# A Mamba block with a gated FFN in eight chunks: small TensorE tasks moved behind other FFN blocks, one normalisation moved up on ScalarE

## The diff under test

Only the order of tasks changes; no instruction is added or dropped. On TensorE (keys are part and place: k = 0 to 7 is behind a gate/up block, 8 to 15 behind a down block, -1 ahead of the part), the transposes for the first normalisation of chunk i+1 go from ahead of the FFN to behind its first gate/up block, and the projections in, x and dt go back by one or two places. The two gate projections go from among gate/up blocks into the downs of parts 1 and 2, and their silus on ScalarE into parts 2 and 3. On ScalarE the first normalisation of chunk i+2 goes from the end of the boundary to behind its first exponentials. On VectorE the mean of the second normalisation is made one step earlier in its scan unit.

```diff
@@ TensorE, body(i)
+                if i > 1:
+                    tasks[0, 1] = lambda: ffn_tail(i - 2)
                 if pre:
-                    tasks[0, -1] = lambda: pre_turn(i + 1, misc_pre(i, 0))
-                if i > 1:
-                    tasks[0, 0] = lambda: ffn_tail(i - 2)
-                if pre:
-                    tasks[0, 1] = lambda: in_proj(i + 1, misc_pre(i, 1), 0)
+                    tasks[0, 0] = lambda: pre_turn(i + 1, misc_pre(i, 0))
+                    tasks[0, 2] = lambda: in_proj(i + 1, misc_pre(i, 1), 0)
                     tasks[0, 7] = lambda: in_proj(i + 1, misc_pre(i, 2), 1)
-                    tasks[1, 0] = lambda: x_proj(i + 1, misc_pre(i, 3))
-                    tasks[1, 3] = lambda: dt_proj(i + 1, misc_pre(i, 4), 0)
-                    tasks[1, 5] = lambda: dt_proj(i + 1, misc_pre(i, 5), 1)
-                tasks[1, 7] = lambda: in_proj(i, misc_post(i, 0), 2)
-                tasks[2, 1] = lambda: in_proj(i, misc_post(i, 1), 3)
+                    tasks[1, 2] = lambda: x_proj(i + 1, misc_pre(i, 3))
+                    tasks[1, 4] = lambda: dt_proj(i + 1, misc_pre(i, 4), 0)
+                    tasks[1, 6] = lambda: dt_proj(i + 1, misc_pre(i, 5), 1)
+                tasks[1, 12] = lambda: in_proj(i, misc_post(i, 0), 2)
+                tasks[2, 12] = lambda: in_proj(i, misc_post(i, 1), 3)
                 tasks[3, 7] = lambda: out_proj(i, misc_post(i, 2))
-                tasks[3, 14] = lambda: post_turn(i, misc_post(i, 3))
+                tasks[3, 13] = lambda: post_turn(i, misc_post(i, 3))
@@ ScalarE, boundary(i)
                 if i < NC - 1:
                     exps(i + 1, 4, 4)
-                post_rstd(i)
+                if i < NC - 2:
+                    apply(0, i + 2)
                 if i < NC - 1:
                     exps(i + 1, 5, 5)
+                post_rstd(i)
                 apply(1, i)
                 if i < NC - 1:
                     exps(i + 1, 6, 6)
                 post_h(i, misc_post(i, 3))
                 if i < NC - 1:
                     exps(i + 1, 7, 7)
-                if i < NC - 2:
-                    apply(0, i + 2)
@@ ScalarE, body(i)
                     if part == 0 and pre:
-                        behind[-1] = lambda: pre_h(i + 1, misc_pre(i, 0))
-                        behind[1] = lambda: take_xs(i + 1, misc_pre(i, 1), 0)
+                        behind[0] = lambda: pre_h(i + 1, misc_pre(i, 0))
+                        behind[2] = lambda: take_xs(i + 1, misc_pre(i, 1), 0)
                         behind[6] = lambda: silu_xc(i + 1, 0)
                         behind[7] = lambda: take_xs(i + 1, misc_pre(i, 2), 1)
                     if part == 1 and pre:
-                        behind[-1] = lambda: silu_xc(i + 1, 1)
-                        behind[2] = lambda: take_xdbl(i + 1, misc_pre(i, 3))
-                        behind[4] = lambda: take_z(i + 1, misc_pre(i, 4), 0)
-                        behind[6] = lambda: take_z(i + 1, misc_pre(i, 5), 1)
-                    if part == 1:
-                        behind[7] = lambda: silu_gate(i, misc_post(i, 0), 0)
+                        behind[0] = lambda: silu_xc(i + 1, 1)
+                        behind[3] = lambda: take_xdbl(i + 1, misc_pre(i, 3))
+                        behind[5] = lambda: take_z(i + 1, misc_pre(i, 4), 0)
+                        behind[7] = lambda: take_z(i + 1, misc_pre(i, 5), 1)
                     if part == 2:
-                        behind[2] = lambda: silu_gate(i, misc_post(i, 1), 1)
+                        behind[1] = lambda: silu_gate(i, misc_post(i, 0), 0)
+                    if part == 3:
+                        behind[1] = lambda: silu_gate(i, misc_post(i, 1), 1)
@@ VectorE, body(i)
                 if pre:
-                    unit(i + 1, 3, (), [lambda: post_mean(i)])
+                    unit(i + 1, 3, [lambda: post_mean(i)])
```

## The computation

```python
# mod: six modulation vectors from L0_c (sa, ca, ga, sb, cb, gb); x is (2, 2048, 128)
h = _layernorm(x) * (1 + ca) + sa
# state-space part
xr = einsum('blh,eh->ble', h, W_in); xs, res = xr[..., :256], xr[..., 256:]
xc = silu(causal_conv4(xs) + conv_b)
x_dbl = einsum('bld,ed->ble', xc, W_x)            # dt (64), B (16), C (16)
delta = softplus(einsum('blr,dr->bld', dt, W_dt) + b_dt)
# h_t = exp(delta*A) * h_{t-1} + delta*xc*B ;  y_t = sum_n h_t*C   (256 channels x 16 states)
x = x + ga * einsum('bld,hd->blh', y * silu(res), W_out)
# feed-forward part: 8 experts, all of them for all tokens, FFN 512
h = _layernorm(x) * (1 + cb) + sb
x = x + gb * sum_e((silu(h @ Wg[e]) * (h @ Wu[e])) @ Wd[e])
```

## The kernel as it stood

| | |
|---|---|
| time, median of 3 (lowest to highest) | 943.9 us (942.19 to 944.9) |
| profiled execution: time, span | 944.68 us, 942.9 us |
| TensorE matmul busy | 761.1 us (81%) |
| VectorE busy | 765.0 us (81%) |
| GpSimd busy | 666.5 us (71%) |
| ScalarE busy | 573.6 us (61%) |
| mean granted TensorE clock | 0.926 of full |
| one scan exponential on ScalarE (L567, two for a unit) | 714 ns |

### One profiled run, no edit

The page is one execution under the profiler, slowest core; times in us unless marked ns, Lnnn a source line. Parts: engine busy times, 40 slices in busy tenths (PEclk is TensorE's granted clock), DMA queues, the critical chain, the costliest instruction groups (busy, mean ns, idle before and its releaser), DMA issues.

```text
span 942.9 us, 8843 instructions
## 1 busy us (share of the span) xinstructions
PE 761.1 (81%) x2512; PEld 464.3 (49%) x2512; DVE 765.0 (81%) x1044; ACT 573.6 (61%) x1023; POOL 666.5 (71%) x430
## 2 busy tenths in 40 slices
PE   4167538898779878898779878898779989997998
PEld 2022125455445545555445545555445555564786
DVE  5997887989687888789687888789687989985664
ACT  3544756676766756666766656666767656533554
POOL 4564665899777995699767995699767997994000
PEclk9587778899999999999989999999989999997999
DMA  8333231222041212222042213122142224200000
GB/s 332 148 112 113 82 121 52 105 91 102 26 154 70 101 68 111 67 92 101 33 146 70 101 67 112 67 93 101 34 145 71 88 67 134 67 1 1 11 1 12
DMA packets 24129, 81.80 MB, mean 87 GB/s; under 512 B 3152, under 2 KB 3472, under 8 KB 23440
## 3 DMA queue, kind: packets, MB, share of 16 engines
q1 hardware_dynamic: 24080, 81.23, 24.3%
HBM read 78.60 MB, written 2.62 MB: 86 GB/s over the span
## 4 chain that ended last, share of the span: by engine, by line
PE 30%; DVE 25%; issue 21%; ACT 20%; POOL 3%; DMA 1%; DVEq 0%; SPq 0%; ACTq 0%; POOLq 0%
ACT ring L567 7%; PE gu L352 7%; DVE ring L781 6%; DVE p_tile L788 6%; DVE dbu L771 6%; PE gu L353 6%; PE gu L354 6%; POOL p_tile L1017 3%; ACT L675 3%; PE misc L307 2%; ACT tok_z L476 2%; PE misc L314 2%; PE acc L359 1%; PE misc L322 1%; DVE gu_hi L859 1%
## 5 line engine op out<-in xcount | busy, mean ns | idle before, releaser
L1017 POOL TENSOR_TENSOR hc<-ring,c_tile 128x1024 f32<-128x1024 f32 x112 | 266.8, 2382 | 118.3 <-DVE ring L781 110.0
L781 DVE TENSOR_TENSOR_SCAN ring<-ring,carry,dbu 128x512 f32<-128x512 f32 x256 | 327.2, 1278 | 20.0 <-ACT ring L567 6.7
L586 ACT ACTIVATE p_tile<-gu 128x512 f32<-128x512 f32 x256 | 151.7, 598 | 228.2 <-PE gu L354 223.8
L352 PE MATMUL gu<-h_hi,gu_hi 128*128 128x512 f32 x512 | 238.7, 466 | 39.5 <-ACT p_tile L586 19.4
L788 DVE TENSOR_TENSOR p_tile<-gu,p_tile 128x512 f32<-128x512 f32 x256 | 173.4, 678 | 98.4 <-PE gu L354 50.8
L354 PE MATMUL gu<-h_hi,gu_lo 128*128 128x512 f32 x512 | 206.4, 403 | 0.0
L353 PE MATMUL gu<-h_lo,gu_hi 128*128 128x512 f32 x512 | 206.2, 403 | 0.0
L359 PE MATMUL acc<-p_tile,wd 128*128 128x512 f32 x448 | 199.8, 596 | 0.0
L771 DVE TENSOR_TENSOR dbu<-b_tile,du 128x512 f32<-128x512 f32 x256 | 176.2, 688 | 10.5 <-ACT du L532 3.5
L567 ACT ACTIVATE ring<-delta,a_neg 128x512 f32<-128x512 f32 x256 | 170.1, 714 | 13.5 <-issue 9.6
L352 PEld LDWEIGHTS gu<-h_hi,gu_hi 128*128 128x128 f32 x512 | 100.4, 196 | 118.0 <-DVE p_tile L788 50.5
(11 more groups left out here) (114 smaller groups left out, 712.1 us busy)
## 6 DMA issues: line engine op xcount, KB each, us to landing
b_tile<-bc_rows SPq DMA_DIRECT2D x64, 512.0 KB, 3.6
c_tile<-bc_rows SPq DMA_DIRECT2D x64, 512.0 KB, 3.7
ring<-in_w_gu SPq DMA_DIRECT2D x4, 1024.0 KB, 8.9
tok_z<-in_x SPq DMA_DIRECT2D x8, 256.0 KB, 4.1
x<-in_x SPq DMA_DIRECT2D x8, 256.0 KB, 2.7
wd<-in_w_d SPq DMA_DIRECT2D x1, 2048.0 KB, 16.2
out_tokens<-x SPq DMA_DIRECT2D x8, 256.0 KB, 2.0
bc_rows<-x_dbl SPq DMA_DIRECT2D x8, 64.0 KB, 3.4
```

The source lines that it names most:

```text
L352: nc.tensor.matmul(to[:], w_hi, h2_hi[:], start=True, stop=False)
L586: nc.scalar.activation(p_tile[:, b % BLOCKS, :], gu_of(b, 0)[:], ACT.Silu).then_inc(silu_done, 1)
L781: nc.vector.tensor_tensor_scan(h, h, dbu_bank[:], carry[:, c % CB, hf, n:n + 1], ALU.mult, ALU.add).then_inc(scan_step, 1)
L1017: nc.gpsimd.tensor_tensor(hc_of(c, u)[:], ring[:, u % SLOTS], c_tile[:, g % ROW_SLOTS], ALU.mult).then_inc(hc_made, 1)
```

## Forecast, written ahead of the run

No engine is full; a chain through ScalarE, TensorE and VectorE sets each chunk's end. 1.75 + 1.5 = 3.25 us in six chunks is 19.5 us, reduced to 18 us for GpSimd: 926 us, range 915 to 938.

## Timing with the edit

The edit saved 2.4% of the run time.

The changed kernel takes 921.0 us (median of 4, 918.03 to 921.88) against 943.27 us before (median of 4): a ratio of 0.9757, 95% interval 0.973 to 0.9784. It is faster by 22.3 us.

The account below looks back on a forecast made before the run.

Parts of the forecast that it names:

- 3.25 us for each of six chunks: Whole chunk: 1.75 us from the boundary plus 1.5 us from part 1, in six chunks 19.5 us.
- The boundary was to give 1.75 us for a chunk: Boundary: normalisation and scaling leave the queue ahead of the first silu; net 1.75 us, within VectorE's 3.41 us idle.
- TensorE's wait of 4.24 us: Boundary: TensorE stands 4.24 us for the first normalisation, then VectorE stands 3.41 us for the first silu.
- The second normalisation was to start 0.5 to 0.7 us later: Boundary, ScalarE: first normalisation waits for GpSimd's last small step, exponentials follow, so the second starts 0.5 to 0.7 us later.
- The way to the other side: Boundaries: ScalarE stalls on GpSimd's late statistics, VectorE behind it; each grows 1 us, about 950 us; chance of slower 0.07.
- Part 0 had no term: Part 0: VectorE sets the end there; no wait that the change touches, so no gain was counted.
- the earlier silu: Part 1: the silu moves up by one ScalarE operation, about 0.7 us.
- The bet on the clock: Part 1, behind TensorE's wait: clock of 0.57 cost about 1.7 us; whether it still drops was open, half counted.
- The gate projections were to give nothing: Gate projections move to places where other engines bind; nothing was counted for them.
- 1.5 us were taken off for GpSimd: Late in a chunk GpSimd is nearly full; allowing for some loss to it, 19.5 us became 18 us.

## Afterwards

### Why the prediction was right, and where its terms were off

The forecast was 926 us (915 to 938), faster; the kernel took 921.0 us, 22.3 us less than before. The main cause is the boundary between two chunks: with that part of the change and the order of part 0 alone the kernel took 925.5 us, 18.9 us less than before. Moving the x, dt and gate projections alone gave 13.9 us (interval 7.9 to 16.9), but together with the first part only some 3 us of that are left. In the whole change TensorE's clock falls to its lower level behind a wait in part 1; with TensorE kept busy in that wait the kernel took 911.6 us.

The forecast's total came out better than its terms. It counted 3.25 us for each of six chunks, less 1.5 us. Five middle chunks gained 5.0 us each on average, the first boundary and its chunk lost 0.6 us, and the end of the run lost 0.9 us. That too little for a chunk and too many chunks partly offset each other is luck.

- **The boundary was to give 1.75 us for a chunk, because the normalisation (1.63 us) and the scaling (0.78 us) leave ScalarE's queue ahead of the first silu.** Right in mechanism, too small. From the boundary's end (`h_lo`, the FFN's last input) to the first product of the FFN the chunk went from 6.42 to 3.95 us, 2.47 us, which is about the two operations together. That ScalarE's queue and not TensorE's wait of 4.24 us set this is shown by two runs. With TensorE's order changed alone the FFN's first matmul waited for the normalisation no more; that stretch fell by the scaling only, to 5.49 us, and the kernel took 935.4 us. With ScalarE's order changed alone that wait went too, but the first silu still stood behind the scaling; the stretch was 4.84 us and the kernel took 930.8 us.
- **The second normalisation was to start 0.5 to 0.7 us later, as the first one waits for GpSimd ahead of it.** Wrong: this is the step that made the term too small. The wait came (1.00 us), yet the second normalisation began 2.22 us behind its statistics, 2.42 before, and from the residual to `h_lo` a middle boundary took 8.73 us, 8.94 before. ScalarE's first step of it did begin later, 1.47 us behind the statistics instead of 0.03. But the change also puts VectorE's mean ahead of a scan of 1.28 us: it now begins 0.03 us after its input, not 1.31 us, and takes 0.16 us instead of 0.50. A smaller part is overlap on ScalarE: the pair of exponentials, counted as 2 x 0.71 us, takes 1.33 us. The Trainium skill says in "ScalarE: Activation LUTs", section "What ACT_TABLE_LOAD costs", that activations issued back to back overlap by about 93 ns; the trace agrees (2 x 0.714 - 1.335 = 0.093 us).
- **The way to the other side was ScalarE stalling on GpSimd's statistics at each boundary, for about 950 us.** Something like it came once. At the first boundary ScalarE stood 11.71 us for them, where before it stood 10.78 us for the second normalisation's statistics, and the FFN's input was 2.3 us later than before. In the middle ones the wait was 1.00 us and the boundary was no longer than before.
- **Part 0 had no term.** It gained 0.7 us for a chunk where TensorE no longer ran the first blocks of the FFN at half clock. Before, the clock of the 4 us behind the boundary's wait was 0.57, and the third product came 5.01 us behind the first; in the changed kernel the clock is 1.00 and the third product comes at 4.30 us. With the x, dt and gate moves alone the clock there was still 0.58 and the third product came at 5.06 us.
- **Part 1 was to give 0.7 us from the earlier silu and half of the 1.7 us of the slow clock.** The 0.7 us came as worked out: from the last product of part 0 to the first of part 1 it is 9.68 us instead of 10.38. The bet on the clock was the right question with the wrong half. The first two products of part 1 come closer (4.45 to 2.52 us), and the stretch behind them grows by 1.56 us (12.26 to 13.82), since the x projection moves into it and the clock there is 0.68. With the x, dt and gate moves alone, in the execution that was traced, the clock stayed at 1.00 behind the same idle time (3.25 us against 3.23), the stretch was 12.18 us, and the chunk gained 3.0 us. With TensorE kept busy in that wait, by computing a gate half again, the stretch was 12.18 us too, and 9.4 us came back. So the slow clock is what stands between the whole change and the sum of its halves. Why it falls in one order and not in the other after equal idle time stays open.
- **The gate projections were to give nothing.** Right in the number: alone they gave a ratio of 0.9999 (0.9988 to 1.001). But it is not that other engines hide them: 1.2 us are won between parts 1 and 2, and the boundary loses as much (45.18 to 46.44 us), as the mean of the second normalisation then meets GpSimd's product early and takes 1.65 us instead of 0.50. What they give within the whole change no run shows.
- **1.5 us were taken off for GpSimd, nearly full late in a chunk.** No run shows such a loss in the whole change: from part 2 to the next boundary a chunk took 45.18 us before and 45.06 us after.

### What to carry to other kernels

Where an engine waits, look at what stands ahead in the queue of the engine it waits for: moving 1.6 us of ScalarE work into a gap of 2.6 us, of which 1.0 us went on waiting for GpSimd, gave 13.7 us; changing TensorE's order alone, so that its wait of 4.2 us no longer held the FFN, gave 9.0 us. Two gains measured one by one need not add; here a slow stretch of TensorE's clock took 9.4 of 32 us, and repeated matmuls in the idle time brought them back. A move that only starts a chain earlier can be given back at the next step that is tied to another engine's phase.

### What the runs showed of the hardware

A two-input operation of VectorE on 128 x 4 elements, 0.16 us with GpSimd idle, lasts until the running operation of GpSimd ends: 0.50 us before and 1.65 us with the gates moved alone, beside products of 2.36 and 2.35 us, and 6.29 us in the last chunk of every kernel, beside a subtraction of 8.82 us. In each of these it ends 0.02 us behind GpSimd's operation. The Trainium skill states in "SBUF — State Buffer", section "Who interferes with whom", that a VectorE instruction with two SBUF inputs contends with a GpSimd one that reads SBUF, and calls contention on the ports that the two share an exclusive lock; these numbers agree, for this operation. In the profile it shows as VectorE busy, not as a wait, so it has to be found by the duration of the row.

TensorE's granted clock went towards its lower level (1.2 of 2.4 GHz) behind an idle time of 3.23 us in the changed kernel (0.50 to 0.72 over the next 5.4 us of the five middle chunks) and stayed at the higher one behind 3.25 us with the x, dt and gate moves alone (1.00 in all five, in the execution that was traced). With TensorE kept busy it was 0.50 behind 2.66 us in the first chunk, so a shorter wait does not by itself keep it up.
